# Attention with a routed expert layer: sixteen expert blocks placed after 24 of 32 tiles and worked ahead of the last tables

## The diff under test

The experts of a block can be told before all rows are counted, where a block is already full. After 24 tiles, sixteen blocks are full whatever the choices are (3072 rows, at most 8 x 127 of them outside full blocks). A new function `early_tables` picks the first sixteen, and they become pairs 0 to 7; the tables after the last tile are made for the other 24 blocks only. The steps of pairs 0 to 2 are written between the last steps of the attention, those of pairs 3 to 7 behind the last tables; the first output store stands behind the last scatter. `mix` uses f32 operands as they are, so the high and low parts of the experts and of the transposed rows are gone (`cut_expert` becomes `add_identity`, `high_xfT` and `low_xfT` become `copy_xfT`). There are ten result buffers for six. The last two tiles of batch 5 are scattered in period 30 instead of 31.

```diff
-    XR, RR, RP = 6, 6, 12
+    XR, RR, RP = 6, 10, 12
+    EB = B - 3
+    ET = (EB + 1) * TT
+    ES = ET - E
+    EQ, FS = ES // 2, NS - ES
+    EG = TT * EB + 9
...
# SyncE
-            sp.wait_ge(tab_done, 2)
+            sp.wait_ge(early_done, 2)
             sp.wait_ge(pads_in, LOADS)
             for j in range(2):
+                sp.wait_ge(scattered[j], LOADS * ET // 2)
+            for G, first, end in ((GALL - 3, 0, 7), (GALL - 2, 7, 11), (GALL - 1, 11, ES)):
+                sp.wait_ge(st_ready, st_at["st", G, HG - 1, TT - 1] + 1)
+                for i in range(first, end):
+                    load_row(i)
+            sp.wait_ge(tab_done, 2)
+            for j in range(2):
                 sp.wait_ge(scattered[j], LOADS * NT // 2)
-            for i in range(NS):
+            for i in range(ES, NS):
                 load_row(i)
...
# GpSimd
-                if G >= 10 and G % 4 in (2, 3) and G < GALL - 1:
+                if G >= 10 and G % 4 in (2, 3) and G < EG + 1:
                     scatter((G - 10) // 4, range(2 * (G % 4 - 2), 2 * (G % 4 - 2) + 2))
+                if G == EG + 1:
+                    scatter(EB, range(TT))
...
-                if G == GALL - 1:
-                    scatter((G - 10) // 4, (2, 3))
...
+            scatter(B - 2, range(TT))
+            scatter(B - 1, range(TT))
+            store_rows(0)
+            for q in range(1, PQ):
                 store_rows(q)
...
# ScalarE, behind the last exponents
+            tail_std(NT - 2)
+            for q in range(3):
                 take_std(q)
+            take_zT(GALL - 1)
+            take_entry(NT - 3)
+            normalize(0)
+            take_entry(NT - 2)
+            copy_xfT(0)
+            tail_std(NT - 1)
+            normalize(1)
+            take_entry(NT - 1)
+            copy_xfT(1)
+            take_entry(NT)
+            normalize(2)
+            take_entry(NT + 1)
+            take_std(3)
+            for q in range(2, PQ):
+                copy_xfT(q)
...
# VectorE
             for G in range(GALL - 1):
                 b = (G - 8) // TT
+                if G == EG + 1:
+                    early_tables()
...
+            row_moments(0)
+            row_moments(1)
+            for step in range(3):
+                token_major(GALL - 2, step)
+            last_z(GALL - 2)
+            for step in range(5):
+                choose(B - 2, step)
+            row_moments(2)
+            last_row(NT - 2)
+            row_scales(0)
+            for step in range(3):
+                token_major(GALL - 1, step)
+            last_z(GALL - 1)
+            row_scales(1)
+            for step in range(3):
+                settle(B - 2, step)
+            last_row(NT - 1)
+            complete(0)
+            row_scales(2)
+            for step in range(5):
+                choose(B - 1, step)
+            complete(1)
+            for step in range(3):
+                settle(B - 1, step)
+            count_blocks()
+            place_slots()
+            row_moments(3)
+            row_scales(3)
+            complete(2)
...
# TensorE
-                    passes = [(l[:, i, j, c, :], r[:, c, cols]) for c in range(KC)
-                              for l, r in ((xfT_hi3, experts_hi), (xfT_lo3, experts_hi), (xfT_hi3, experts_lo))]
+                    passes = [(xfT[:, i, j, c, :], experts[:, c, cols]) for c in range(KC)]
...
+            gate_entry(NT - 3)
+            gate_entry(NT - 2)
+            pe.wait_ge(max_done, 2 * HG * GALL)
+            pe.wait_ge(early_done, 2)
+            pe.wait_ge(experts_added, KC * E)
             transpose_rows(0)
+            mix(0)
+            gate_entry(NT - 1)
             transpose_rows(1)
-            for q in range(PQ):
+            gate_entry(NT)
+            mix(1)
+            gate_entry(NT + 1)
+            transpose_rows(2)
+            transpose_rows(3)
+            for q in range(2, PQ):
+                if q == EQ:
+                    pe.wait_ge(tab_done, 2)
                 mix(q)
-                if q + 2 < PQ:
+                if q + 2 < PQ and q not in (EQ - 2, EQ - 1):
+                    transpose_rows(q + 2)
+                if q == EQ - 1:
+                    transpose_rows(q + 1)
                     transpose_rows(q + 2)
```

More of the change, by code:

```diff
@@ L138, in xattn_ffn_kernel @@
         gate = sb("gate", [P, KC, E])
-        experts_hi = sb("experts_hi", [P, KC, NE], F32R)
-        experts_lo = nc.alloc_sbuf_tensor_at("experts_lo", [P, KC, NE], F32R, offset=v_offset)
+        ctx_parts = sb("ctx_parts", [P, 4 * KC * S], F32R)
         xfT_hi = sb("xfT_hi", [P, 2, KC, P], F32R)
@@ L198, in xattn_ffn_kernel @@
             for i, name in enumerate(("wk_lo", "wv_lo", "wq_lo"))]
-        ctx_halves = experts_hi[:, :, :].rearrange("p c n -> p (c n)")[:, 0:4 * KC * S].rearrange(
+        ctx_halves = ctx_parts[:, :].rearrange(
             "p (i j c s) -> p i j c s", i=2, j=2, c=KC)
@@ L227, in xattn_ffn_kernel @@
         base_tab, expert_tab = take(NS).bitcast(I32), take(NS).bitcast(I32)
-        base, again, penalty = take(NS), take(NS), take(NS)
+        base, again, penalty = take(FS), take(FS), take(NS)
         out_at = take(RR).bitcast(I32)
@@ L232, in xattn_ffn_kernel @@
         upper_f = zt[:, 1, 0:4, :].rearrange("p c d -> p (c d)")
-        xfT_hi3, xfT_lo3 = [nc.alloc_sbuf_tensor_at(name, [P, 2, 2, KC, P], F32R, offset=q_offset + at)[:, :, :, :, :]
-                            for name, at in (("xfT_hi3", 0), ("xfT_lo3", 4 * 4 * KC * P))]
-        q_free = nc.alloc_sbuf_tensor_at("q_free", [P, RR * D], F32, offset=q_offset + 8 * 4 * KC * P)
+        xfT = nc.alloc_sbuf_tensor_at("xfT", [P, 2, 2, KC, P], F32, offset=q_offset)[:, :, :, :, :]
+        q_free = nc.alloc_sbuf_tensor_at("q_free", [P, RR * D], F32, offset=q_offset + 4 * 4 * KC * P)
         k_free = nc.alloc_sbuf_tensor_at("k_free", [P, 8 * 2 * D], F32, offset=k_offset)
@@ L240, in xattn_ffn_kernel, with over_values @@
         at = RP * RW
[L241 to L245, removed]
+        spent = [KC * NE]
+        def over_values(n):
+            spent[0] += n
+            return v_flat[:, spent[0] - n:spent[0]]
+        xf = [over_values(2 * D).rearrange("p (j d) -> p j d", j=2) for i in range(2)]
+        bn4 = over_values(24).rearrange("p (i j w) -> p i j w", i=2, j=2)
+        mv4 = over_values(16).rearrange("p (i j w) -> p i j w", i=4, j=2)
+        std4 = over_values(8).rearrange("p (i j) -> p i j", i=4)
+        rs4 = over_values(16).rearrange("p (i w j) -> p i w j", i=4, w=2)
+        early_over = over_values(E * ET).rearrange("p (e k) -> p e k", e=E)
+        early_under = over_values(E * E).rearrange("p (e k) -> p e k", e=E)
+        early_past = over_values(ES * (E - 1)).rearrange("p (i e) -> p i e", e=E - 1)
+        early_part = over_values(ES * (E - 1)).rearrange("p (i e) -> p i e", e=E - 1)
+        early_sum1, early_sum3, early_base = [over_values(ES) for _ in range(3)]
+        early_counts, full, full_ends, taken, early_ends, early_grow, left = [over_values(E) for _ in range(7)]
+        taken_ends = over_values(E + 1)
+        begin = over_values(1)
         counts, blocks, ends, ends_all, grow, grow2, total2 = [k_free[:, at + E * i:at + E * (i + 1)] for i in range(7)]
@@ L249, in xattn_ffn_kernel @@
         under = work[:, 512:512 + E * E].rearrange("p (e k) -> p e k", e=E)
[L250 to L253, removed]
+        past = work[:, 1024:1024 + FS * (E - 1)].rearrange("p (i e) -> p i e", e=E - 1)
+        part1 = work[:, 1536:1536 + FS * (E - 1)].rearrange("p (i e) -> p i e", e=E - 1)
+        part2 = work[:, 2048:2048 + FS * (E - 1)].rearrange("p (i e) -> p i e", e=E - 1)
+        sum1, sum2, sum3, direct = [work[:, 2560 + 64 * i:2560 + 64 * i + FS] for i in range(4)]
         op_scr = nc.dram_tensor("op_scr", [B, 2, KC, 2 * DH, HH * S], F32, kind="Internal").ap()
@@ L357, in xattn_ffn_kernel @@
         tab_done = sem("tab_done")
+        early = sem("early")
+        early_done = sem("early_done")
         row_loaded = [sem(f"row_loaded{j}") for j in range(RP)]
@@ L366, in xattn_ffn_kernel @@
         xfT_ready = sem("xfT_ready")
-        xfT_high = sem("xfT_high")
-        xfT_low = sem("xfT_low")
+        xfT_copied = sem("xfT_copied")
         mixed = sem("mixed")
@@ L400, in xattn_ffn_kernel @@
         MORE = 7 + 4 * E - 1 + 2
-        XFT_BANKS = (0, 1)
-        MIX_BANKS = (2, 3, 4)
+        XFT_BANKS = (4, 5)
+        MIX_BANKS = (2, 3, ZT_BANK)
         @block.sync
@@ L679, in scatter, with add_identity @@
                                                  rows[:, TT * b + t, :], None).then_inc(scattered[b % 2], LOADS)
-            def cut_expert(e):
+            def add_identity(e):
                 pool.wait_ge(experts_in, LOADS * (e + 1))
@@ L700, in _ @@
                 if NT // 2 + 2 <= G < NT // 2 + 2 + E:
[L701 to L702 removed]
+                    add_identity(G - NT // 2 - 2)
+                if G >= 10 and G % 4 in (2, 3) and G < EG + 1:
```

(203 more changed lines are left out.)

20 lines of the change are left out of this document (2 added, 18 removed).

## What the kernel has to compute

```python
# x, ctx: (8, 512, 256) f32
def attention(enc, dec):               # 16 heads of 16
    q, k, v = dec @ Wq.T + bq, enc @ Wk.T + bk, enc @ Wv.T + bv    # split into heads
    z = softmax(q @ k.T) @ v           # heads joined again
    return layernorm(z + dec) * gamma + beta

x = x + attention(ctx, layernorm(x))

def ffn(x):                            # 8 experts, each 256 x 256
    chosen = argmax(x @ gate_w.T)      # one expert a row
    return x + expert_w[chosen] @ x

x = x + ffn(layernorm(x))
```

## Where the time went without the edit

| | |
|---|---|
| median of three executions | 581.15 us |
| profiled execution | 580.9 us, span 579.1 us |
| PE busy | 509.5 us (88%) |
| DVE busy | 482.8 us (83%) |
| ACT busy | 416.3 us (72%) |
| POOL busy | 291.3 us (50%) |
| 40 output stores on POOL (L723) | 39.4 us busy, 36.7 us idle before them |

### One profiled run, no edit

The page is one execution under the profiler, slowest core; times in us unless marked ns, Lnnn a source line. Parts: engine busy times, 40 slices in busy tenths (PEclk is TensorE's granted clock), DMA queues, the critical chain, the costliest instruction groups (busy, mean ns, idle before and its releaser), DMA issues.

```text
span 579.1 us, 10815 instructions
## 1 busy us (share of the span) xinstructions
PE 509.5 (88%) x3052; PEld 277.7 (48%) x3052; DVE 482.8 (83%) x865; ACT 416.3 (72%) x881; POOL 291.3 (50%) x489
## 2 busy tenths in 40 slices
PE   3899998999999999999999999999999983177770
PEld 2888885534334444444444444444444332066660
DVE  5888977968999999999999999999999446478870
ACT  5456563457898898988898988988898972266640
POOL 9123112300444545654654887797653784127673
PEclk9799998558999999999999999999999997579995
DMA  8589993622363233433433443443331101335530
GB/s 272 200 313 339 338 279 132 185 67 68 86 158 99 78 95 84 120 80 91 124 90 105 117 130 113 132 122 99 102 107 44 51 11 55 91 107 173 170 121 28
DMA packets 64505, 74.94 MB, mean 129 GB/s; under 512 B 22079, under 2 KB 39871, under 8 KB 64449
## 3 DMA queue, kind: packets, MB, share of 16 engines
q1 hardware_dynamic: 60992, 65.86, 38.6%
q0 software_dynamic: 3456, 8.41, 3.9%
HBM read 46.95 MB, written 28.33 MB: 130 GB/s over the span
## 4 chain that ended last, share of the span: by engine, by line
PE 71%; DVE 7%; issue 7%; DMA 6%; SPq 5%; ACT 3%; POOL 2%; ACTq 0%; POOLq 0%; DVEq 0%
PE ps L1448 21%; PE ps L1324 18%; PE ps L1434 14%; PE ps L1303 9%; DMA k_free<-sorted_scr 2%; PE ps L1355 2%; PE ps L1464 2%; PE ps L1460 2%; DVE row_max L947 2%; SPq L460 2%; PE ps L1372 1%; SPq L476 1%; PE ps L1360 1%; DMA work<-in_x 1%; ACT xfT_hi L893 1%
## 5 line engine op out<-in xcount | busy, mean ns | idle before, releaser
L947 DVE TENSOR_REDUCE row_max<-ps 128x2 f32<-128x1024 f32 x256 | 305.0, 1206 | 25.8 <-PE ps L1324 22.8
L827 ACT ACTIVATE work<-ps 128x512 f32<-128x512 f32 x512 | 274.0, 602 | 40.7 <-PE ps L1434 37.1
L1434 PE MATMUL ps<-q_op,k_op 50*128 50x512 f32 x512 | 208.3, 469 | 3.8 <-ACT work L827 1.9
L1324 PE MATMUL ps<-k_op,q_op 48*128 48x512 f32 x512 | 181.8, 465 | 4.4 <-DVE row_max L947 4.1
L1324 PEld LDWEIGHTS ps<-k_op,q_op 48*128 48x128 f32 x512 | 80.8, 196 | 130.1 <-DVE row_max L947 96.0
L1448 PE MATMUL ps<-work,v_aug 128*32 128x512 f32 x1024 | 138.2, 614 | 0.8
L1434 PEld LDWEIGHTS ps<-q_op,k_op 50*128 50x128 f32 x512 | 93.6, 191 | 44.8 <-ACT work L827 27.8
L723 POOL DMA_INDIRECT out<-q_free,work x40 | 39.4, 985 | 36.7 <-DVE q_free L1272 25.9
L588 POOL TENSOR_TENSOR shift_parts<-maxT,shift_parts 128x32 fp32r<-128x32 f32 x32 | 8.1, 253 | 97.5 <-ACT shift_parts L758 97.2
L678 POOL DMA_INDIRECT sorted_scr<-rows,work x32 | 32.9, 1030 | 14.7 <-DVE work L1101 7.2
L584 POOL TENSOR_TENSOR experts_hi<-work,experts_hi 128x1024 fp32r<-128x1024 f32 x7 | 16.7, 2383 | 46.3 <-ACT experts_hi L764 46.2
(11 more groups left out here) (162 smaller groups left out, 825.4 us busy)
## 6 DMA issues: line engine op xcount, KB each, us to landing
op_scr<-parts SPq DMA_DIRECT2D x32, 512.0 KB, 3.9
q_op<-op_scr SPq DMA_DIRECT2D x64, 128.0 KB, 2.6
k_op<-op_scr SPq DMA_DIRECT2D x64, 128.0 KB, 2.7
k_free<-sorted_scr SPq DMA_DIRECT2D x40, 128.5 KB, 2.4
work<-in_ctxT SPq DMA_DIRECT2D x8, 512.0 KB, 5.7
work<-in_x SPq DMA_DIRECT2D x8, 512.0 KB, 6.2
q_op<-op_scr SPq DMA_DIRECT2D x64, 64.0 KB, 2.5
k_op<-op_scr SPq DMA_DIRECT2D x64, 64.0 KB, 2.7
```

Of the source, the lines that this page charges most:

```text
L827: nc.scalar.activation(probs[slot], st_bank("st", G, h, kt), ACT.Exp).then_inc(exp_done, 1)
L947: nc.vector.reduce_max(row_max[:, i, at:at + 2], mx_bank(G, unit), AX_X).then_inc(max_done, 1)
L1324: ins = nc.tensor.matmul(mx_bank(G, unit)[:, second, :], q_op[rows_of, pair, qt * P:(qt + 1) * P], k_op[rows_of, pair, :], start=True, sto ...
L1434: nc.tensor.matmul(bank, k_op[rows_of, pair, kt * P:(kt + 1) * P], q_op[rows_of, pair, :], start=True, stop=True).then_inc(st_ready, 1)
```

## Measured

The kernel now needs 2.5% more time.

The change made the kernel slower: 594.92 us median (590.33 to 597.39, four runs) against 580.37 us in the runs beside it. The ratio is 1.0254, 95% interval 1.0217 to 1.0292. The ratio leaves out slow runs, such as the one of 593.65 us of the kernel before. The profiled execution took 595.78 us, with a span of 594.0 us.

The account below looks back on a forecast made before the run. GpSimd was taken to bound the tail, storing straight after its last scatter: 499 + 40 x 1.31 + 7.7 = 559 us of span, or 561 us of time, range 554 to 571.

Parts of the forecast that it names:

- forecast gain: Whole kernel: a span of 559 us, 20 less than 579.1, or 561 us of time.
- 1.31 us a store: Tail, GpSimd: with ten result buffers and GpSimd the slowest engine, forty output stores take 40 x 1.31 us.
- The overlap that was forecast: Tail: six early pairs are worked while tables, scatters and loads of the other twelve run.
- The first store starts straight behind the last scatter: Tail, GpSimd: it stores straight after its last scatter instead of waiting 20.7 us.
- The delay of the last scatter: End of attention: early steps on the path add 4 us to the last scatter, which then ends near 499.
- The end of the kernel behind the last store's issue: Kernel's end: 7.7 us added to the span after the forty stores.
- The slow clock: Early steps at attention's end: a product took 2.92 us at the slow clock against 1.68 us at the fast one.
- The way to a slower end that was named: Two early pairs serial ahead of last tables (about 14 us), f32 products 3.3 us a pair: about 583 us.

## Looking back

### Why the prediction was wrong

The prediction was 561 us, faster by 3.3%; measured were 594.9 us, slower by 2.5%, an end to which it had given a chance of 0.03.

- **Main cause.** The early pairs ran in series. In the order of VectorE's instructions the scales of a pair stand behind the final addition of a pair two earlier, which waits for that pair's product. Only then can ScalarE normalize and TensorE transpose the next pair; and the product that stands behind these transposes in TensorE's order waits with them, though its own operands were ready 7.5 us before. That made 7.6 us a pair. With only the scales moved ahead of that addition the kernel took 578.8 us instead of 594.9. With moments and scales ahead of the addition of three pairs earlier, for all pairs, and transposes behind every product (the deeper order), it took 564.7 us. The kernel before took 580.4 us. So all of the loss, and most of the forecast gain with it, hangs on the order.
- **VectorE takes its work strictly in order.** The trace shows it idle for 5.75 us at the addition while the two scales behind it, 0.15 and 0.16 us long, did not depend on what it waited for. The Trainium skill, "PSUM — Partial Sum Buffer", section "Engine vs sequencer instructions", says it of ScalarE, VectorE and GpSimd: "queues are strict FIFO". The trace agrees, by those 5.75 us.
- **The step that failed: 1.31 us a store.** The prediction took GpSimd as the slowest engine for all forty stores, 40 x 1.31 = 52 us. That asks for a pair every 2.6 us. It compared the engines by their work a pair, and never followed one pair around the new order to see what its next step waits for. Measured were 2.16 us a store, 84.3 us from the first to the last, of which GpSimd waited 37.3 us for results. The stores of the early pairs came 2.91 us apart, then 7.8 us passed at the seam, and those of the late pairs came 1.43 us apart. That the diff puts `complete(q - 2)` between `row_moments(q)` and `row_scales(q)`, where the kernel before had the addition of four pairs earlier, could be read ahead of the run. Even in the deeper order, at the upper clock, TensorE and not GpSimd set the pace: 2.8 us a pair, where two stores one behind the other take 2.58 us.
- **The overlap that was forecast.** Six early pairs were to be worked while tables, scatters and loads of the others run. Their first product started at 504.99 us, 4.2 us after the last scatter had been issued, so tables and scatters were over by then.
- **What was right.** The first store starts straight behind the last scatter, 14.9 us earlier than before. The delay of the last scatter was put at 4 us and measured 5.5 (issued until 500.8 us instead of 495.25; 4.5 to 5.3 us in the traces of the three kernels with a changed order or filler). The end of the kernel behind the last store's issue was put at 7.7 us and measured 7.6 (586.4 to 594.0).
- **The clock.** The slow clock was in the prediction only for the two earliest pairs. In the kernel after, the granted clock was 0.67 from 500 to 542 us, part of the time at 1.2 and part at 2.4 GHz, behind the tables, where TensorE had nothing for 8.6 us. Products took up to 3.78 us there against 1.99 at the upper level. With idle transposes that held TensorE busy in the gaps the kernel took 586.4 us, so the clock was worth about 8.5 us; but a pair still took 5.7 to 5.8 us. With the deeper order the clock was back at 1.00 from 510 us on, without any filler. So the low clock was in the main a result of the serial chain, which it then made longer.
- **The way to a slower end that was named** was two serial pairs ahead of the last tables and dearer f32 products. Neither made the loss. The last scatter came only those 5.5 us later, and the f32 products alone, put into the kernel before, gave 579.3 us, no difference from before (ratio 0.9971, 0.9939 to 1.0003).
- **What stays open.** The 5.5 us of the last scatter were not split by an experiment, nor were the 14 us between the two reordered kernels split between the deeper order and the seam. The deeper order has stores 1.50 us apart ((559.2 - 500.8) / 39), not 1.31: one wait of 4.34 us ahead of the first pair behind the tables, and from there on mostly TensorE's 2.8 us a pair. Whether the f32 products, 0.31 us a pair dearer, cost time there was not tried.

### What to carry to other kernels

When work is moved forward into a pipeline over several engines, busy time a round on each engine is only a lower bound. Follow one item around the program orders, and for each step that waits ask which short, independent step stands behind it. Here two scales of 0.15 us behind one waiting addition made rounds of 7.6 us; with these scales alone moved, the same rounds took 4.4 us ((521.82 - 504.35) / 4). How many pairs earlier the addition is that a pair's scales have to wait behind decides how far the engines overlap, so that number is to be compared before and after: it was four in the kernel before, two in the kernel after, and three and four in the two reordered ones. A change that has the right idea and a worse time is worth one run with the order alone changed.

### What the runs showed of the hardware

- A pair's product of f32 operands (four products of 256 columns, eight instructions) took 1.99 us at full clock; the twelve split products took 1.68 us. The straight form was dearer on TensorE by only 0.31 us a pair and saved VectorE 0.69 us; put into the kernel before, neither showed in the time.
- With sixteen idle transposes (1.91 us) behind each early product, a product took 1.89 to 1.99 us, the time of the upper clock, from product 4 on. Without them products 2 to 5 took 3.00 to 3.78 us; 3.78 us is also what the first product took in the kernel before with f32 products, where the granted clock was 0.50 (505 to 510 us).
